# Six local-attention and feed-forward layers on one core: a small product, two bank copies, a transpose and two issue places are moved between engines

## The diff under test

The multiplication that turns the row maximum into the bias of the exponentials is done by GpSimd instead of VectorE, between its additions; the minus sign moves into the reduction. Of the four mixed banks, ScalarE copies the first two and VectorE the other two, at the head of its slot, with a semaphore for each. The tile of x is transposed straight from `y`, without GpSimd's copy into `yc`. The fold of the next layer's weights is issued one place earlier (places 0 and 1 of the slot instead of 1 and 2), and so is the expansion of the first chunk (place 1 instead of 2). The hunk that renames the semaphores is left out.

```diff
...
@@ -957,7 +957,6 @@
     def sem(name):
         return ctx.enter_context(nc.semaphore("b_" + name))
 
-    yc = sb("yc", [P, 2, P])
     xT = sb("xT", [P, WIN + NTOK + 1])
     xw = sb("xw", [P, NT, 2, P])
     sq = sb("sq", [P, 4, 512])
@@ -1040,9 +1039,6 @@
         back, k = {2: (2, 0), 3: (2, 1), 0: (3, 2), 1: (0, None)}[t]
         return (i - back, k) if k is not None and live(i - back) else None
 
-    def expand_after(k):
-        return 2 if k == 0 else 1
-
     def fold_at(i, t):
 
         layer, piece = (0, t) if i == 0 else ((i - 1) // NB + 1, (i - 1) % NB)
@@ -1061,8 +1057,9 @@
 
             def turn_x(i, t):
 
-                wait(pe, ycd, NT * i + t + 1)
-                pe.transpose(OB[1][:, 0:P], yc[:, t % 2, :], ident[:, :]).then_inc(xt_mm, 1)
+                if t == 0:
+                    wait(pe, yd, i - NB + 1)
+                pe.transpose(OB[1][:, 0:P], y_cols(i, t * P, P), ident[:, :]).then_inc(xt_mm, 1)
 
             def turn_windows(i, t):
 
@@ -1078,7 +1075,7 @@
                         wait(pe, wa_ld, attn_ready(i // NB))
                 wait(pe, rot, 4 * g + j - 1)
                 if j < 2:
-                    wait(pe, z_ev, NWIN * (g - 4) + j + 1)
+                    wait(pe, z_act, 2 * (g - 4) + j + 1)
                 pe.matmul(PJ[j % 2][:, :], xT[:, WIN + t * P:WIN + (t + 1) * P],
                           cols(W, i, WSZ, O_QKV + 512 * j, 512), start=True, stop=True).then_inc(qk_mm, 1)
 
@@ -1087,7 +1084,7 @@
                 g = NT * i + t
                 if j < 2:
                     pe.wait_ge(added, 4 * g + j + 1)
-                    wait(pe, z_ev, NWIN * (g - 3) + j + 3)
+                    wait(pe, z_dve, 2 * (g - 3) + j + 1)
                 else:
                     pe.wait_ge(normd, 2 * g + j - 1)
                 wait(pe, tr_ev, 4 * g + j - 1)
@@ -1142,7 +1139,8 @@
             def attend(i, t, f, fold):
 
                 g = NT * i + t
-                wait(pe, z_ev, NWIN * (g + 1))
+                wait(pe, z_act, 2 * (g + 1))
+                wait(pe, z_dve, 2 * (g + 1))
                 wait(pe, resid, g)
                 if i % NB == 0 and t == 0:
                     pe.wait_ge(vo_ev, NB * (i // NB + 1))
@@ -1227,14 +1225,14 @@
                         turn_xn(i - 2, g)
                     if live(i, t, 1):
                         turn_qk(*lagged(i, t, 1), j)
+                    if fold and j == 0:
+                        turn_values(*fold, g)
+                    if fold and j == 1:
+                        fold_values(*fold)
                     if t == 1 and j == 1 and live(i - 3):
                         contract(i - 3, g)
-                    if f and j == expand_after(f[1]):
+                    if f and j == 1:
                         expand(*f, g)
-                    if fold and j == 1:
-                        turn_values(*fold, g)
-                    if fold and j == 2:
-                        fold_values(*fold)
                 if live(i, t, 4):
                     attend(*lagged(i, t, 4), f, fold)
                 if f:
@@ -1293,9 +1291,9 @@
             def copy_z(i, t):
 
                 act.wait_ge(z_mm, NT * i + t + 1)
-                for w in range(NWIN):
+                for w in range(2):
                     act.activation(zT[:, :, WIN * w:WIN * w + WIN], Z[w][:, :].rearrange("p (h n) -> p h n", h=HEADS),
-                                   ACT.Copy).then_inc(z_ev, 1)
+                                   ACT.Copy).then_inc(z_act, 1)
 
             def exponentials(i, t, e):
                 g = NT * i + t
@@ -1360,21 +1358,21 @@
                 if live(i, t, 4):
                     copy_z(*lagged(i, t, 4))
                 for j in range(4):
-                    if fold and j == 3:
-                        copy_folded(*fold)
                     if live(i):
                         square(i, t, j)
                     if t == 2 and j == 0 and live(i - 2):
                         copy_xn(i - 2)
                     if live(i, t, 1):
                         copy_qk(*lagged(i, t, 1), j)
+                    if fold and j == 0:
+                        copy_values(*fold)
                     if fold and j == 1:
-                        copy_values(*fold)
+                        copy_folded(*fold)
                     if t == 1 and j == 1 and live(i - 2):
                         layernorm(i - 2)
-                    if f and j == expand_after(f[1]):
+                    if f and j == 1:
                         load_table(3 * f[0] + f[1], 0)
-                    if f and j == expand_after(f[1]) + 1:
+                    if f and j == 2:
                         gelu(*f)
                 if f:
                     load_table(3 * f[0] + f[1], 1)
@@ -1446,16 +1444,20 @@
                 dve.tensor_scalar(ssq[:, 0, 2 * HEADS:], mv[:, :, 1], EPS, None, ALU.add).then_inc(lnc, 1)
                 dve.wait_ge(lnc, LN_STEPS * i + 3)
 
+            def copy_z(i, t):
+
+                dve.wait_ge(z_mm, NT * i + t + 1)
+                for w in range(2, NWIN):
+                    dve.tensor_copy(zT[:, :, WIN * w:WIN * w + WIN],
+                                    Z[w][:, :].rearrange("p (h n) -> p h n", h=HEADS)).then_inc(z_dve, 1)
+
             def row_max(i, t, e):
 
                 g = NT * i + t
                 dve.wait_ge(s_mm, g + 1)
+                wait(dve, nbd, 2 * (g - 1) + e + 1)
                 dve.tensor_reduce(mx[:, e, :], SC[e][:, :].rearrange("p (q k) -> p q k", q=PAIRS), AX,
-                                  ALU.max).then_inc(mxd, 1)
-                dve.wait_ge(mxd, 2 * g + e + 1)
-                dve.wait_ge(newt, POOL_NEWTON * NEWTON * (g + 1))
-                scale = rn[:, t, 0:HEADS].rearrange("p (q e) -> p e q", e=2)[:, e, :]
-                dve.scalar_tensor_tensor(nb[:, e, :], mx[:, e, :], -1.0, scale, ALU.mult, ALU.mult).then_inc(nbd, 1)
+                                  ALU.max, negate=True).then_inc(mxd, 1)
 
             def row_sums(i, t):
                 g = NT * i + t
@@ -1501,6 +1503,8 @@
 
             def slot(i, t):
                 f = ffn_at(i, t)
+                if live(i, t, 4):
+                    copy_z(*lagged(i, t, 4))
                 if live(i, t, 3):
                     row_sums(*lagged(i, t, 3))
                 if live(i):
@@ -1531,14 +1535,6 @@
 
         @block.gpsimd
         def _(pool):
-            def copy_y(i, t):
-
-                g = NT * i + t
-                if t == 0:
-                    wait(pool, yd, i - NB + 1)
-                wait(pool, xt_mm, g - 1)
-                pool.tensor_copy(yc[:, t % 2, :], y_cols(i, t * P, P)).then_inc(ycd, 1)
-
             def add(i, t, j):
                 g = NT * i + t
                 pool.wait_ge(rot, 4 * g + j + 1)
@@ -1575,6 +1571,14 @@
                 scale = rn[:, t, 8 * j:8 * j + 8].unsqueeze(2).broadcast_to([P, 8, DH])
                 pool.tensor_tensor(half, half, scale, ALU.mult).then_inc(normd, 1)
 
+            def exp_bias(i, t, e):
+
+                g = NT * i + t
+                pool.wait_ge(mxd, 2 * g + e + 1)
+                wait(pool, p_exp, 2 * (g - 1) + e + 1)
+                scale = rn[:, t, 0:HEADS].rearrange("p (q e) -> p e q", e=2)[:, e, :]
+                pool.tensor_tensor(nb[:, e, :], mx[:, e, :], scale, ALU.mult).then_inc(nbd, 1)
+
             def normalize_p(i, t):
                 pool.wait_ge(invd, NT * i + t + 1)
                 p = pr[:, t % 2, :, :, :].rearrange("p q e k -> p (q e) k")
@@ -1586,16 +1590,15 @@
             pool.memset(wvT[:, :, :, :], 0.0)
             pool.memset(gT[:, 2, :], 1.0).then_inc(cleared, 1)
             pool.wait_ge(cleared, 2)
-            copy_y(0, 0)
 
             def slot(i, t):
-                if live(i, t, -1):
-                    copy_y(*lagged(i, t, -1))
                 if live(i, t, 3):
                     normalize_p(*lagged(i, t, 3))
-                if live(i):
-                    for j in range(4):
+                for j in range(4):
+                    if live(i):
                         add(i, t, j)
+                    if j % 2 == 0 and live(i, t, 2):
+                        exp_bias(*lagged(i, t, 2), j // 2)
                 if live(i) or live(i - 2) and t == 0:
                     newton(i, t)
                 if live(i):
```

More of the change, by code:

```diff
@@ L995, in stage_b @@
                                      "wvT", "vo"))
-    sq_ev, tr_ev, p_exp, z_ev, xnd, xn_ev, ge_ev, xt_ev, xw_ev, fw_ev, vo_ev = (
-        sem(n) for n in ("squared", "qkT_copied", "p_exp", "mixed_copied", "y_normed", "hT_copied", "gelu", "xT_copied",
+    sq_ev, tr_ev, p_exp, z_act, xnd, xn_ev, ge_ev, xt_ev, xw_ev, fw_ev, vo_ev = (
+        sem(n) for n in ("squared", "qkT_copied", "p_exp", "mixed_copied_act", "y_normed", "hT_copied", "gelu", "xT_copied",
                          "windows_copied", "wvT_copied", "vo_copied"))
     tables_in = sem("function_table_loaded")
-    rot, ssqd, seeded, mxd, nbd, sumd, invd, ptd, resid, lnc, gtd, yd = (
```

(7 more changed lines are left out.)

## The program it belongs to

```python
def attn_layer(x, Wqkv, qs, ksc, Wo):      # 16 heads of 64
    q, k, v = split(shift_tokens(x) @ Wqkv)
    q, k = l2norm(q) * qs, l2norm(k) * ksc
    q = q * cos * scale + rotate_half(q) * sin * scale
    k = k * cos * inv + rotate_half(k) * sin * inv
    # windows of 32 tokens; each looks at itself and the one before it
    sim = einsum('bhwie,bhwje->bhwij', q, look(k)) * 8.0
    attn = softmax(where(mask, -max, sim), -1)
    return einsum('bhwij,bhwje->bhwie', attn, look(v)) @ Wo

def ffn_layer(x, g, bln, W1, b1, W2, b2):  # 128 -> 2 * 341 -> 128
    xn = layernorm(x) * g + bln
    a, gate = split(xn @ W1 + b1)
    return a * gelu(gate) @ W2 + b2

for i in range(6):
    x = attn_layer(shift_tokens(x), ...) + x
    x = ffn_layer(shift_tokens(x), ...) + x
```

## The kernel as it stood

| What | Value |
|---|---|
| measured, median of 3 | 2158.58 us |
| the profiled execution's own time | 2152.22 us |
| its span | 2150.4 us |
| TensorE (PE) busy | 1909.9 us, 89% |
| ScalarE (ACT) busy | 1712.7 us, 80% |
| VectorE (DVE) busy | 1640.3 us, 76% |
| GpSimd (POOL) busy | 1359.6 us, 63% |
| bias product on VectorE (L1458), one instruction, between 600 and 2100 us | 166 ns shortest, 804 ns median, 1721 ns longest |
| copy of one mixed bank on ScalarE (L1297), between 600 and 2100 us | 349 seen, 608 ns each |

### One profiled run, no edit

One profiled execution on the slowest core, in us unless ns is written; L12 is line 12 of the kernel. 1 busy time (PEld: TensorE's weight loads), 2 busy tenths in 40 slices (PEclk: granted clock), 3 DMA queues, 4 the chain that ended last, 5 costly groups with the idle time before them and its releaser, 6 DMA issues. The chain is left out here.

```text
span 2150.4 us, 61371 instructions
## 1 busy us (share of the span) xinstructions
PE 1909.9 (89%) x23634; PEld 1273.0 (59%) x23634; DVE 1640.3 (76%) x3047; ACT 1712.7 (80%) x4261; POOL 1359.6 (63%) x2268
## 2 busy tenths in 40 slices
PE   5899998678999999999999999999999999999984
PEld 4455655445666566656666566656666666666662
DVE  4567777578887888787888888888778788888851
ACT  3676676267888888888888988888889888898874
POOL 0555555367776666767667766676666776676640
PEclk9999999889999999999999999999999999999997
DMA  4100000100001000010000010000100000000000
GB/s 129 67 1 1 1 1 1 41 2 6 3 17 48 7 2 7 17 47 5 4 7 17 9 41 7 7 17 2 48 7 7 5 14 7 7 7 2 7 7 25
DMA packets 53050, 35.21 MB, mean 16 GB/s; under 512 B 35716, under 2 KB 48392, under 8 KB 51992
## 3 DMA queue, kind: packets, MB, share of 16 engines
q1 hardware_dynamic: 50152, 29.00, 4.7%
q10 hardware_dynamic: 2608, 2.26, 0.3%
HBM read 23.88 MB, written 1.09 MB: 12 GB/s over the span
## 5 line engine op out<-in xcount | busy, mean ns | idle before, releaser
L1400 DVE TENSOR_TENSOR b_rot<-bank,tab 128x1024 f32<-128x1024 f32 x384 | 465.7, 1219 | 290.6 <-ACT b_sq L1278 288.8
L1547 POOL TENSOR_TENSOR b_qk<-b_rot 128x512 f32<-128x512 f32 x384 | 477.9, 1277 | 9.2 <-DVE b_rot L1400 9.2
L1306 ACT ACTIVATE b_pr<-bank,b_nb,b_rn 128x64 f32<-128x64 f32 x1536 | 461.0, 405 | 5.9 <-DVE b_nb L1458 5.3
L1082 PE MATMUL bank<-W,b_xT 128*128 128x512 f32 x768 | 406.0, 611 | 10.1 <-DVE b_rot L1400 2.2
L1154 PE MATMUL bank<-b_vo,b_zT 128*128 128x128 f32 x3072 | 366.3, 278 | 52.7 <-ACT b_gel L1314 35.1
L1154 PEld LDWEIGHTS bank<-b_vo,b_zT 128*128 128x128 f32 x3072 | 351.9, 192 | 72.2 <-issue 72.2
L1560 POOL TENSOR_TENSOR b_nt<-b_rn 128x32 f32<-128x32 f32 (+2 forms) x294 | 70.8, 241 | 442.7 <-DVE b_rn L1430 427.3
L1278 ACT ACTIVATE b_sq<-bank 128x512 f32<-128x512 f32 x384 | 232.3, 605 | 72.7 <-PE bank L1082 67.9
L1095 PEld LDWEIGHTS bank<-ident,b_qk 128*128 128x128 f32 x1536 | 185.1, 141 | 170.3 <-issue 136.3
L643 POOL TENSOR_TENSOR pr<-pr,rinv 128x128 f32<-128x128 f32 (+3 forms) x256 | 175.1, 721 | 141.3 <-DVE rinv L866 141.3
L1095 PE MATMUL bank<-ident,b_qk 128*128 128x128 f32 x1536 | 235.3, 276 | 8.8 <-POOL b_qk L1576 8.4
(11 more groups left out here) (175 smaller groups left out, 3054.9 us busy)
## 6 DMA issues: line engine op xcount, KB each, us to landing
W<-in_L_ffn_Wqkv SPq DMA_DIRECT2D x6, 1536.0 KB, 6.8
bias<-bias_rows SPq DMA_DIRECT2D x4, 1024.0 KB, 9.5
W<-in_L_ffn_Wo SPq DMA_DIRECT2D x6, 512.0 KB, 7.0
b_xs<-y SPq DMA_DIRECT2D x24, 128.0 KB
b_xs<-y SPq DMA_DIRECT2D x24, 127.0 KB
out<-x SPq DMA_DIRECT2D x4, 256.0 KB, 2.6
WF<-in_L_ffn_W SPq DMA_DIRECT2D x3, 341.0 KB
b_WF_odd<-in_L_ffn_W SPq DMA_DIRECT2D x3, 341.0 KB
```

What stands on the lines that cost most here:

```text
L1082: pe.matmul(PJ[j % 2][:, :], xT[:, WIN + t * P:WIN + (t + 1) * P], cols(W, i, WSZ, O_QKV + 512 * j, 512), start=True, stop=True).then_inc( ...
L1306: last = act.activation(pr[:, t % 2, q, e, :], SC[e][:, 2 * WIN * q:2 * WIN * (q + 1)], ACT.Exp, bias=nb[:, e, q:q + 1], scale=rn[:, t, h: ...
L1400: dve.tensor_tensor(rot2[:, j, :, :].rearrange("p k (h d) -> p k h d", d=DH), PJ[j % 2][:, :].rearrange("p (h d) -> p h d", d=DH).unsqueez ...
L1547: pool.tensor_tensor(halves(qk[:, t % 2, j, :]), halves(rot2[:, j, 0, :]), halves(rot2[:, j, 1, :])[:, :, ::-1, :], ALU.add).then_inc(adde ...
```

## Measured

The kernel now needs 2.6% less time.

The changed kernel takes 2099.81 us (median of 4 runs, 2099.42 to 2101.56) beside 2157.07 us for the kernel before on the same chip: a ratio of 0.9742 with a 95% interval of 0.9725 to 0.9758. The profiled execution spans 2097.6 us, 52.8 us less than before.

What follows compares the result with a forecast made beforehand. TensorE bounds the layers (busy 460.6 of 500 us); 60 of 90.6 us waiting go, 69 us over the layers, less 10 for new waits, leaves 58: 2100 us, between 2065 and 2140 in 8 cases of 10.

Steps and rivals of the forecast that it cites:

- The bias product: VectorE, before gate and turn of p: 820 ns, mostly stall behind GpSimd's addition; on GpSimd, turn about 1 us earlier (mix waits 32.8).
- The places: Output product on TensorE: expansion and fold one place earlier take most of the waits for GELU (31.3 us) and folded values (13.3).
- The split of the copies: ScalarE loses two copies, 1.2 us of a tile's 17.9 us, bringing the end of the exponentials forward (13.2 us wait).
- The sum: TensorE's four largest waits: 60 of 90.6 us in 1500 go, 69 us over the layers; new waits return 10, leaving 58.
- The 1715 us: Time the layers' 96 tiles were taken to last, used to scale the 60 us saved in 1500 to 69 us.
- The new waits that it named: Row sums and first rotation behind VectorE's copies, GpSimd's second addition behind the first row maximum: some 10 us back.
- the strongest way to the other side: VectorE heads each tile waiting for the mix, rotations start 1 us later in every tile, unhidden: 2185 us; slower 0.07.

## Review

### Why the prediction was right

**The total.** 2100 us (2065 to 2140) was forecast and 2099.8 measured, beside 2157.1 before. The main cause: TensorE, which bounds the layers, waited less behind two things, VectorE's bias product and the late issue of the fold and of the first expansion. With the bias product put back on VectorE alone the kernel took 2121.4 us, with fold and first expansion put back at their old places alone 2123.6 us. With both kept and the rest of the change undone it took 2106.3 us, beside 2150.1 for the kernel before on the same chip: these two carry 44 us of the gain of 57. The closeness of the total owes much to errors that cancelled, as follows.

**The bias product: right, and shown.** The prediction took its 820 ns for eight elements to be a stall behind GpSimd's running addition, in front of the gate and of the turn of p (the transpose of the exponentials), for which the mix, TensorE's product of p with the windows of x, waited 32.8 us. After the change the mix has no such wait. With the product back on VectorE its wait was 47.6 us. On the chip, a multiplication with one tensor input at the same place still took 856 ns and the kernel 2125.4 us; a reduction there, with the same waits, took 161 ns and the kernel 2098.6 us (the mix still waited 18.0 us in all, under 0.3 us at a time, at no cost in time). So it was neither the place nor the semaphores but the kind of operation. The kernel before shows the same in its timeline (start us, us):

```profile
1301.76 1.90 POOL L1581 TENSOR_TENSOR b_pr<-b_pr,b_rinv 128x1024 f32<-128x1024 f32 x1
1302.79 0.90 DVE L1458 SCALAR_TENSOR_TENSOR b_nb<-b_mx,b_rn 128x8 f32<-128x8 f32 x1
```

Both end within 0.03 us of each other (1303.66 and 1303.69). Of the 192 products in that trace 191 begin inside an instruction of GpSimd, and 190 of these end within 0.06 us of the end of one. Only half of them, 95, begin inside an addition as the prediction had it; 66 begin inside the normalization of p, as here, and 22 inside that of k. The Trainium skill, page "SBUF — State Buffer", section "Who interferes with whom", says that a VectorE instruction with two SBUF inputs (beside a GpSimd instruction that reads SBUF), or one in a mode that uses both ports, which copies and one-input multiplications can enter, competes with GpSimd for one pair of ports; whichever starts second is blocked until the other has ended, while on this chip a reduction never competes. The traces agree: 819 ns median with two inputs, 856 with one, 161 with the reduction. The ports themselves show in no trace.

**The places: right in direction, larger than their two waits.** The prediction counted the waits of the output product for the GELU (31.3 us) and for the folded values (13.3 us). The first fell to 1.9 us and the second is gone. It missed that the fold stood behind the contraction (2.84 us, the second product of the feed-forward part) on TensorE, so that ScalarE idled 40.5 us for the value weights in 18 slots, up to 2.3 us at a time; after, 0.2 us, and with the old places 40.5 again. With the old places the commonest slot with a fold takes 18.23 instead of 17.44 us.

**The split of the copies: wrong step.** The prediction had ScalarE's saving of 1.2 us per tile bring the end of the exponentials forward and remove the 13.2 us that the masks (the first matmuls of a slot) waited for it. That wait grew to 64.7 us, and with all copies back on ScalarE it was 64.1 and the kernel took 2103.8 us, within its uncertainty of the full change. ScalarE's copies lie under masks, scores and first projection on TensorE, which themselves start only when the exponentials end: the saving fell into ScalarE's wait for that projection, the idle time before its squares, 50.9 us before, 140.5 after, and 72.1 with the copies back. The exponentials didn't end earlier: in the first and the last of a sequence's four slots the last one ends 16.5 us (median) after the slot's first mask matmul before the change, after it, and with the copies back.

**The sum: right by errors that cancelled, which is luck.** Two thirds of 90.6 us of waiting in 1500 were to go, carried over to the layers' 1715 us, and 10 us to come back in new waits: 58 us. In the windows read, 32.8 + 31.3 + 13.3 - 1.9 = 75.5 us went and 64.7 - 13.2 = 51.5 came back at the masks, five times the 10 us. What was left, 24 us, is also what TensorE's idle time fell by in the 81 slots from the fourteenth on, a slot being the time from one tile's first mask matmul to the next tile's (108.8 to 84.5 us, at full granted clock in both); with 4.6 us less busy time these slots won 28.9 us. The other 24 of the 52.8 us between the two profiled executions lie mostly outside the stretch whose waits the sum was read from: 12.6 us in the layers' slots before those, 7.9 us behind them, and 3.4 us ahead of the layers' first projection, where hardly anything was changed. The product on VectorE is part of it: with it put back, slots that hold no feed-forward work took 15.6 us instead of 14.2 to 14.9. The clock may be another part: in the stretch behind the 81 slots the mean granted clock was 0.82 before and 0.91 after, from 450 to 500 us 0.92 and 0.97. How much it gave wasn't isolated. The 1715 us, 17.9 a tile, stand in no row; from mask to mask the trace has 17.3 us a tile.

**The new waits that it named.** VectorE's copies push the row sums back by 1.2 us, but the second rotation starts where it did with all copies on ScalarE, within 0.1 us, so the delay of all rotations that the strongest way to the other side (2185 us) rested on doesn't come about. GpSimd's addition behind the first row maximum leaves no new wait on TensorE either (its waits for GpSimd's q and k are 0.3 us after, 1.6 before).

**What bounds it now.** With two of sixteen exponential instructions per tile merged into others, the changed kernel took 2073.5 us, 22 to 26 us less, and the masks waited 35.3 us. So the end of the exponentials is the bound in three slots of four. In the slot with the contraction, which stayed at 17.45 us, it isn't: there TensorE is busy 17.27 of 17.44 us.

### What to carry to other kernels

A tiny operation on VectorE with two inputs in SBUF, or a multiplication with one, cost here what was left of GpSimd's running instruction: compare shortest, median and longest duration before calling it small, and give it to GpSimd (207 ns here) or to an operation that doesn't stall. Taking load off a busy engine pays only where that engine, not its partner in the loop, ends last: look whether the freed time would fall into a wait it already has. An instruction placed behind a long one in an in-order queue delays the engine that consumes it as much as the one that issues it, so read both engines' waits.

### What was not expected of the hardware

A multiplication with one tensor input in SBUF, of eight float32 elements a partition, stalls behind GpSimd like the two-input one: 189 ns at the shortest, 856 at the median, 1692 at the longest, and of the 191 that began inside an instruction of GpSimd each ended within 0.06 us of the end of one, while a reduction from SBUF of the same size kept to 161 to 167 ns. GpSimd itself was not slowed by any of it: its addition takes 1277 ns with the product on VectorE and 1279 ns with it on GpSimd.
